# Issuing the result gathers of a mixture-of-experts half block by block instead of in one run

### Which function is being tuned?

```python
flat = normed.reshape(-1, d)                       # 4096 tokens x 128
probs = jax.nn.sigmoid(flat @ router_w.T)          # 8 experts
scores, idx = jax.lax.top_k(probs, 2)
w = scores / (jnp.sum(scores, axis=-1, keepdims=True) + 1e-06)
h = jnp.maximum(jnp.einsum('td,edh->teh', flat, ew1) + eb1, 0.0)    # 128 -> 512
eo = jnp.einsum('teh,eho->teo', h, ew2) + eb2                        # 512 -> 128
routed = jnp.einsum('teo,te->to', eo, comb)        # comb: w at idx, 0 elsewhere
return shared + routed.reshape(b, s, -1)           # shared: one dense expert
...
x = x + ffn(layernorm(x))
```

### What was edited?

GpSimd no longer issues the 32 gathers of the first half in one run. Before the two gathers of tile b it waits until `by` has reached HBLK + 3 + 3b // 2, which is 42, 43, 45, 46, 48, ... 63, 64 for b = 0 .. 15: one tile per one and a half blocks of the second half. VectorE's steps for the additions change from HBLK + 14 + 3b // 2 (53, 54, 56, 57, 59, 60, ...) to HBLK + 14 + 6 (b // 4) + b % 4 (53, 54, 55, 56, 59, 60, 61, 62, ...). The first tile of each group of four keeps its step, the third and fourth move one step forward.

```diff
@@ -1008,6 +1008,7 @@
                     for r in range(CHUNKS_OUT):
                         pool.wait_ge(stored[r], 16 * len(range(r, HCHUNK, CHUNKS_OUT)))
                     for b in range(HALF):
+                        pool.wait_ge(s["by"], HBLK + 3 + 3 * b // 2)
                         for n in range(2):
                             pool.indirect_dma_start(yg[n][:, b], None, self.ys[0:HBLK * P],
                                                     bass.IndirectOffsetOnAxis(self.slots[:, b, n:n + 1], 0),
@@ -1303,7 +1304,7 @@
                         nc.vector.scalar_tensor_tensor(self.x[:, b], yg[1][:, b], self.gates[:, b, 1:2],
                                                        self.x[:, b], ALU.mult, ALU.add).then_inc(s["add1"], 1)
 
-                    ADD_AT = [HBLK + 14 + 3 * b // 2 for b in range(HALF)]
+                    ADD_AT = [HBLK + 14 + 6 * (b // GB) + b % GB for b in range(HALF)]
                     for k in range(NBLK + 3):
                         for b in range(HALF):
                             if k == ADD_AT[b]:
```

### What did one profiled run look like?

The page is one execution under the profiler, slowest core; times in us unless marked ns, Lnnn a source line. Parts: engine busy times, 40 slices in busy tenths (PEclk is TensorE's granted clock), DMA queues, the critical chain, the costliest instruction groups (busy, mean ns, idle before and its releaser), DMA issues. The chain is left out here.

```text
span 886.9 us, 19516 instructions
## 1 busy us (share of the span) xinstructions
PE 729.6 (82%) x6628; PEld 540.6 (61%) x6654; DVE 541.9 (61%) x1395; ACT 510.1 (58%) x824; POOL 315.9 (36%) x495
## 2 busy tenths in 40 slices
PE   6899999995738775599995189998488899998997
PEld 5556666663626653488884078887255566665453
DVE  6788887673646672255551046656387798776563
ACT  4468888883615761255552045555267688886343
POOL 5755554213378547200006700002666533112110
PEclk9989999997668886699997589998689899999699
DMA  6686554611012221012112111205855434410011
GB/s 201 101 173 122 114 104 102 132 32 50 25 55 83 78 84 54 30 49 72 46 49 62 53 49 48 58 25 143 130 108 102 109 74 78 79 38 2 13 37 47
DMA packets 72369, 66.76 MB, mean 75 GB/s; under 512 B 8114, under 2 KB 63316, under 8 KB 72020
## 3 DMA queue, kind: packets, MB, share of 16 engines
q1 hardware_dynamic: 57764, 51.88, 26.5%
q0 software_dynamic: 4096, 8.40, 3.4%
q10 hardware_dynamic: 10416, 5.25, 2.1%
HBM read 21.55 MB, written 16.65 MB: 43 GB/s over the span
## 5 line engine op out<-in xcount | busy, mean ns | idle before, releaser
L576 DVE TENSOR_REDUCE a_negmax<-psum 128x4 f32<-128x512 f32 x256 | 164.6, 685 | 8.6 <-PE psum L690 7.2
L443 ACT ACTIVATE temp<-psum 128x1024 f32<-128x1024 f32 x128 | 131.1, 1024 | 22.1 <-PE psum L708 16.2
L1323 DVE TENSOR_TENSOR f_h_lo<-psum,f_h_hi 128x512 fp32r<-128x512 f32 x78 | 53.9, 692 | 108.2 <-ACT f_h_hi L1106 95.1
L690 PE MATMUL psum<-a_k_stack,a_q_stack 96*128 96x256 bf16 x512 | 84.2, 282 | 7.5 <-DVE a_negmax L576 6.1
L722 PE MATMUL psum<-temp,a_v_st 128*18 128x128 f32 x2048 | 81.8, 277 | 5.2 <-ACT temp L443 1.6
L971 POOL DMA_INDIRECT xs<-scratch,slots x64 | 67.9, 1061 | 48.0 <-DVE slots L1240 30.0
L1099 ACT ACTIVATE f_hid<-psum 128x512 f32<-128x512 f32 x78 | 46.6, 597 | 61.6 <-PE psum L1450 40.7
L708 PE MATMUL psum<-a_q_stack,a_k_stack 128*128 128x128 bf16 x1024 | 80.0, 222 | 1.2 <-ACT temp L443 0.5
L708 PEld LDWEIGHTS psum<-a_q_stack,a_k_stack 128*128 128x128 bf16 x1024 | 65.3, 100 | 17.0 <-issue 16.1
L722 PEld LDWEIGHTS psum<-temp,a_v_st 128*18 128x18 f32 x2048 | 46.6, 97 | 47.4 <-issue 39.4
L377 POOL CAST a_nm_cols<-a_negmax 128x16 bf16<-128x16 f32 x64 | 13.6, 212 | 172.7 <-DVE a_negmax L576 172.6
(11 more groups left out here) (231 smaller groups left out, 1672.8 us busy)
## 6 DMA issues: line engine op xcount, KB each, us to landing
a_k_stack<-a_k_parts SPq DMA_DIRECT2D x192, 64.0 KB
a_q_stack<-a_q_parts SPq DMA_DIRECT2D x96, 128.0 KB
xs<-zeros ACTq DMA_DIRECT2D x8, 640.0 KB, 5.1
f_w_in<-in_f_w SPq DMA_DIRECT2D x18, 256.0 KB
scratch<-xs SPq DMA_DIRECT2D x18, 256.0 KB, 3.4
ys<-f_hid SPq DMA_DIRECT2D x18, 256.0 KB, 2.4
scratch<-in_ctx SPq DMA_DIRECT2D x16, 256.0 KB
x<-in_x SPq DMA_DIRECT2D x8, 256.0 KB, 5.5
```

The source lines that it names most:

```text
L443: nc.scalar.activation(pt[:, unit].rearrange("p a b t -> p (a b t)"), ps[:, bank:bank + 2].rearrange("p a n -> p (a n)"), ACT.Exp, scale=S ...
L576: nc.vector.tensor_reduce(negmax[:, b % 2, :, 2 * unit:2 * unit + 2].rearrange("p n b -> p b n"), ps[:, P1_BANK + unit % 2].rearrange("p ( ...
L690: last = nc.tensor.matmul(ps[:, P1_BANK + unit % 2, 2 * j * P:2 * (j + 1) * P], q_cols(b, blk, STACK_ROWS), k_cols(b, blk, STACK_ROWS, sli ...
L1323: nc.vector.tensor_tensor(h_lo[:, n % 2], ps[:, H_BANKS[n % 2]], h_hi[:, n % 2], ALU.subtract,).then_inc(s["bh_lo"], 1)
```

### How fast was the old version?

| | us |
|---|---|
| median of 3 runs | 884.38 |
| the runs | 883.95, 884.38, 891.09 |
| the profiled execution | 888.71 |
| its span | 886.9 |

### What happened to the run time?

Change in run time: -3.6%.

The changed kernel takes 858.38 us (median of 4 runs, 850.29 to 863.92), the kernel before 887.05 beside it (4 runs, 883.95 to 891.09). The ratio is 0.9644, with a 95% interval from 0.9549 to 0.9739: faster by 3.6%. The ratio leaves out the run of 863.92, which at 1.6% above the fastest of this kernel counts as a slow one. The profiled execution took 860.72 us against 888.71, 28.0 less.

A forecast was written before the change was run, and what follows sets the result against it. TensorE was taken as the bound, except where engines stop beside GpSimd's gathers. Median 884.4 - 38.5 for the stop + 3 for remaining lateness = 848.9, taken as 850; range 845 to 874.

The forecast's parts named there:

- the case that it held most likely: Second half of ffn0: the stop of the engines vanishes, time 846 to 858; chance 0.57.
- rival 1: Second half of ffn0: each pair of gathers still costs 0.5 to 1.1 us, time 858 to 872; chance 0.22.
- The hole: Stop of TensorE, VectorE and ScalarE in ffn0's second half while GpSimd issues gathers; said to cost 38.5 us.
- A pair ... comes every 1.5 blocks: GpSimd's new pace in ffn0: two gathers take 2.5 us, every 3.7 us; cost 0, with 17.6 as other end.
- the free start of three gathers: Start of the old 32-gather run: three gathers, 3.7 us, held up nothing, as double buffers took up 1.31 us lateness.
- The price in attention 1: Attention 1 steps take 6.24 us with pairs of gathers, 5.13 without; 1.1 us per pair, upper bound 17.6 for all.
- A brake: GpSimd's waits count blocks, so delayed blocks delay the next pair of gathers and lateness can't keep growing; no separate size.
- The additions at no cost: VectorE in ffn0's second half: 32 additions of 0.344 us, some one step earlier, cost 0.
- The rule on ports: Skill text that PE and ACT never wait on anyone; by it gathers couldn't stop ScalarE and time would be 884.
- Rival 2: The stop in ffn0 has another cause or costs 1.2 us per gather anywhere; time 884, chance 0.15.
- Rivals 3 and 4: Pairs stop handoffs 2.5 us each and lower the clock, 913, chance 0.06; or waits open already passed, not separately priced.
- 9 tenths or more of most slices: Page's slices of TensorE: busy for that share, so taken as the bound wherever nothing holds it up.

### Why was the prediction right?

The measured 858.38 lies in the range of 845 to 874, and the direction and the mechanism hold; the forecast of 850 was 8 us low. By the prediction's own bands 858.38 lies just outside the case that it held most likely (846 to 858) and at the edge of rival 1 (858 to 872).

- **The hole is what the change removes**: right. 38.5 us were read off the reductions; without gathers the stretch of 30 reductions is 38.0 us shorter. Reading one row per block before and after a disturbance gave the size to half a microsecond.
- **It comes from GpSimd's dense sequence of indirect DMAs, the first of which are free**: right, and shown by the run without gathers and four lengths of sequence. The prediction's word "dense" was too weak: it is not GpSimd's busy time, as the run with memsets shows.
- **"A pair ... comes every 1.5 blocks", followed by "1.2 us of nothing"**: wrong, and this is the step that failed. 3b // 2 steps by one and two blocks alternately, so two pairs join into four gathers, followed by 3.4 to 3.8 us of nothing. I put 0 for the residual and 3 us into the forecast; it is 6.0. That it stayed so small is in part luck: the free start of three gathers, on which the 0 rested, says nothing of a fourth. The bound of 17.6 from attention 1 held.
- **The price in attention 1, 1.1 us per pair**: an upper end only, and untested, since the edit that was to take them apart didn't. The 6.24 us per step, from which it was read, is itself 5.88 to 6.36 in the runs that leave attention 1 alone.
- **"A brake"**: not needed. The run with memsets between the gathers has none and loses nothing.
- **The additions at no cost**: right, 78.2 against 78.3.
- **The rule on ports**: by the Trainium skill, "SBUF — State Buffer", section "Who interferes with whom", ScalarE waits on nobody's port. The trace agrees in that memsets writing SBUF from GpSimd cost nothing (71.7 us), and that ScalarE's instructions last no longer inside the hole; but ScalarE does wait for up to 24.68 us beside indirect DMAs, so the rule can't be read as "ScalarE is not disturbed". Rival 2 is out: without gathers the hole is gone, and no price per gather fits all lengths.
- **Rival 1, thinner but not gone (858 to 872)**: what it foresaw, reductions late behind the gathers, is what is seen, but behind fours and not behind pairs; its price was 8 to 15 us and the measured one is 6.0, between it and the forecast's 3. Of the 8 us of the median above the forecast the gathers in a row thus explain 3; the other 5 are less than what the profiled execution lost before the block stage, 7.8, but whether they are the same was not shown for the timed runs.
- **Rivals 3 and 4**: the clock stayed at 1.00 from 460 to 560 us, and GpSimd waited at the first count.
- **"9 tenths or more of most slices"** was misread: it is 20 of the 40 in the earlier trace rows. Nothing in the sum hangs on it.

### What carries over to other kernels?

When several engines that have nothing in common stop at once, look for the one that doesn't stop, and ask how long its sequence has been going; compare sequences of several lengths before asking for the mechanism. Put other work or a wait between indirect DMAs on GpSimd wherever the other engines hand over to each other several times per step of 2.5 us: here sequences of up to three cost 0.6 us in all and one of 32 cost 38. When a pace is written as an integer division, write down the numbers it gives, and look at which of them are neighbours. And look in the trace whether an edit changed the order on the queue: moving half of a pair to the other end of a loop's step only made it the neighbour of the next pair.

### What was not expected of the hardware?

- An unbroken sequence of indirect DMAs on GpSimd delays handoffs among TensorE, ScalarE and VectorE. ScalarE idles up to 1.8 us with at most 3 in a row, which double buffers take up, 1.3 to 3.3 us after 4 where 0.48 is regular; 8 in a row lose 6.5 us, and within 32 ScalarE idles up to 24.68 us. What is delayed inside the chip, no run here shows.
- It doesn't depend on the rows (32 or 128: 111.3 and 110.3 us), and plain copies of 64 KB in sequence, from GpSimd or SyncE, don't do it (71.7 us).
- One memset of 0.95 us between two gathers avoids it altogether (72.3 us).
- An indirect gather of 128 rows occupies GpSimd for 0.94 us and 0.30 until the next, one of 32 rows for 0.86; a plain copy of the same 64 KB for 0.54 with nothing between.
